# Attention outputs by way of a DRAM scratch instead of a VectorE turn and eight TensorE transposes

## The chip, the cores and the metric

One core of a Trainium2 chip runs the kernel. Its engines are TensorE (PE), VectorE (DVE), ScalarE (ACT), GpSimd (POOL) and SyncE (SP), which here only issues DMAs. The metric is device time in microseconds (us) for one launch; the profile is one execution taken by the hardware profiler.

## The reference

Four sequences of 2048 tokens, 512 features, all in float32:

```python
x = x + attn(layernorm(x))     # 16 heads of 32
x = x + ffn(layernorm(x))

# attn
q = xn @ Wq + bq
k, v = split((xn @ Wdown + bdown) @ Wup + bup)      # latent of 128
q, k = rope(q), rope(k)
att = softmax(einsum('bthd,btgd->bthg', q, k) / sqrt(32))   # over the 16 heads of one token
out = einsum('bthg,btgd->bthd', att, v) @ Wout + bout
# ffn
s = xn2 @ Win + bin                                  # 64 channels
g = sum_h(relu(s * W1 + b1) * W2) + b2               # 16 inner values per channel
out = g @ Wout2 + bout2
```

The attention is between the heads of one token, so tokens never mix, and rotating queries and keys of one token by the same angle leaves their products unchanged; the kernel leaves the rotation out.

## The kernel before, in words

The 8192 tokens are cut into 32 blocks of 256, a block being two tiles of 128 tokens. A matrix product of full precision is made from three passes (`PASSES`): each operand is split into a high part, which ACT rounds, and a low part, which is the rest, and high by high, high by low and low by high are added up in PSUM. So each operand of a product needs a `copy_hi` on ACT and a subtraction (`split_lo`) on DVE before PE may use it.

The work of a block is spread over four steps. In step s, PE works on block s (latent, query, key and value products), on block s-1 (scores, head outputs), on block s-2 (output product) and on block s-3 (feed-forward part). Each engine has its own program, written out by hand: `step(s, par)` in the order in which the engine takes it, called 35 times (the middle as a loop that is unrolled by two); PE, DVE, ACT and POOL close with a `tail`, which does the last of blocks 30 (`e`) and 31 (`f`). The engines meet in semaphores only; `wait_block(engine, signal, per_block, b)` waits until block b has given its counts. All DMAs are issued by SP in program order, on one queue.

On PE a step runs: scores, latent, `x2T_transposes`, query product of tile 0, `ffn_input`, `oT_transposes`, query product of tile 1, key product and value product (both `up_product`), output product of tile 0, `hidden_sums`, output product of tile 1, `xT_transposes`, `ffn_output`, `head_outputs`. The banks of PSUM are shared in time. `ffn_input` writes bank 1, ACT's `ffn_input_biased` reads it into `s_ffn`, and the key product, which writes banks 0 and 1, waits for that (`s_ready` of block s-3, the first live one of its `bank_users`).

The way of the attention outputs, which the change touches: `head_outputs(b)` (line 996) leaves them in banks 6 and 7 with a head's 32 features on partitions and (token, head) along the row. In the next step DVE's `turn_outputs` (line 735) turns 32x32 squares into `o_tok`, tokens on partitions; PE's `oT_transposes` (line 874) makes eight 128x128 transposes to put features on partitions in banks 4 and 5; ACT's `copy_hi` (line 501) writes `oT_hi`, DVE's `split_lo` (line 672) `oT_lo`; then `out_product` (line 983) runs. Right behind its copy of `oT_hi`, ACT makes `s_ffn` (line 582) and the eight `relus` (line 549).

SP's step issues: the load of `x_tok` for block s+2, the load of `x_res` for block s-1, eight copies of `pT` into `p_diag`, four copies of `k_col` into `k_diag`, and the store of block s-3 (`out`). The store waits for DVE's last sum of that block; the two loads of the next step stand right behind it and their own conditions were met long before.

## Time and profile before

| | |
|---|---|
| median of 3 runs | 903.84 us (902.76 to 906.57) |
| profiled execution, own time | 904.36 us |
| its span, first to last instruction | 902.3 us |
| PE busy | 858.3 us, 95% |
| PE weight loads (beside PE) | 727.4 us, 81% |
| DVE busy | 757.8 us, 84% |
| POOL busy | 542.3 us, 60% |
| ACT busy | 529.8 us, 59% |
| granted TensorE clock, mean | 0.986 of full |
| DMA | 80.55 MB, mean 89 GB/s, 29.9% of 16 engines' time |

Busy shares are means over the whole run. A PE row's end is modelled, and rows of one engine overlap by a little, so distances between starts are the better measure. The time of a DMA on SP's timeline is its issue; its landing comes later and stands in a table of its own.

### The profile page before, as it was taken

The page shows a single profiled execution, that of the slowest core. Times are in us where ns is not written, and L with a number is a line of the kernel's source. Part 1 is how long each engine was busy: PE and PEld are TensorE (multiplying, and loading weights), DVE is VectorE, ACT ScalarE, POOL GpSimd, SP SyncE. Part 2 cuts the span into 40 slices and gives each one's busy share as a digit, 9 for nine tenths or more (in the row PEclk, how much of TensorE's full clock was granted, in tenths as well). Part 3 has the DMA queues.
Part 4 walks back from the last instruction along what each step waited for, and adds up shares of the span by engine and source line. Part 5 has one row for each costly group of instructions (what it writes and reads, how often), then busy time and mean ns, then how long its engine had stood idle before and what let it go on. Part 6 is the DMA issues. An engine that isn't in the chain of part 4 may idle for free.

```text
span 902.3 us, 22504 instructions
## 1 busy us (share of the span) xinstructions
PE 858.3 (95%) x8704; PEld 727.4 (81%) x8704; DVE 757.8 (84%) x1165; ACT 529.8 (59%) x1096; POOL 542.3 (60%) x527
## 2 busy tenths in 40 slices
PE   4879999999999999999999999999999999999865
PEld 3668888888888888888888888888888888888654
DVE  4698888899888889988888998888899888888742
ACT  5635565656756565675656566565656656554443
POOL 4577765566566556666655666665566666566330
PEclk9999999999999999999999999999999999999986
DMA  8222332332333133233223323322332332222201
GB/s 250 97 84 81 105 97 50 101 100 85 96 104 94 46 105 105 78 96 105 81 58 105 102 81 96 105 86 54 105 100 82 97 105 81 59 83 77 66 24 46
DMA packets 36110, 80.55 MB, mean 89 GB/s; under 512 B 13424, under 2 KB 13936, under 8 KB 36080
## 3 DMA queue, kind: packets, MB, share of 16 engines
q1 hardware_dynamic: 36080, 80.13, 29.9%
q8 instruction: 21, 0.34, 0.2%
q14 instruction: 9, 0.07, 0.0%
HBM read 38.16 MB, written 16.78 MB: 61 GB/s over the span
## 4 chain that ended last, share of the span: by engine, by line
PE 91%; DVE 4%; ACT 2%; POOL 1%; DMA 0%; issue 0%; ACTq 0%; POOLq 0%
PE ps L983 21%; PE ps L923 19%; PE ps L967 10%; PE ps L874 9%; PE ps L948 7%; PE ps L996 6%; PE ps L893 6%; PE ps L906 5%; PE ps L934 5%; PE ps L1008 3%; ACT h_ffn L549 0%; DVE stats L678 0%; DMA x_tok<-in_L_attn_x_dram 0%; ACT out_tok L512 0%; ACT x_unread L527 0%
## 5 line engine op out<-in xcount | busy, mean ns | idle before, releaser
L397 POOL TENSOR_TENSOR k_col<-k_col,bk_col 128x1024 f32<-128x1024 f32 x32 | 77.2, 2413 | 118.9 <-DVE k_col L689 118.9
L549 ACT ACTIVATE h_ffn<-s_ffn,b_col,w_col 128x256 f32<-128x256 f32 x256 | 129.7, 590 | 2.9
L591 ACT ACTIVATE g_parts<-ps,b_col 64x128 fp32r<-64x128 f32 x64 | 23.2, 363 | 158.8 <-PE ps L948 158.0
L431 POOL TENSOR_TENSOR prob<-prob,p_rsum 128x512 f32<-128x512 f32 x64 | 66.7, 1063 | 64.7 <-DVE p_rsum L752 64.7
L512 ACT ACTIVATE out_tok<-x,shift,rstd 128x512 f32<-128x512 f32 x64 | 48.7, 808 | 67.4 <-POOL shift L391 67.4
L777 DVE TENSOR_TENSOR x<-ps,x_res 128x512 f32<-128x512 f32 x64 | 44.3, 691 | 41.1 <-PE ps L983 40.1
L397 POOL TENSOR_TENSOR v_col<-v_col,bv_col 128x1024 f32<-128x1024 f32 x32 | 77.4, 2419 | 0.0
L397 POOL TENSOR_TENSOR q_col<-q_col,bq_col 128x1024 f32<-128x1024 f32 x32 | 76.0, 2374 | 2.1 <-DVE q_col L689 2.1
L449 POOL TENSOR_TENSOR x1b<-x,bo_row 128x1024 f32<-128x1024 f32 x32 | 76.8, 2400 | 0.0
L441 POOL TENSOR_TENSOR x_res<-x_res,bo_row 128x1024 f32<-128x1024 f32 x32 | 76.7, 2398 | 0.0
L983 PE MATMUL ps<-wo_hi,oT_hi 128*128 128x512 f32 x256 | 74.2, 412 | 1.6 <-DVE oT_lo L672 1.6
L923 PE MATMUL ps<-wq_hi,xT_hi 128*128 128x512 f32 x256 | 74.8, 414 | 0.0
L689 DVE STREAM_TRANSPOSE q_col<-ps 128x512 f32<-128x512 f32 x64 | 68.1, 1064 | 3.4 <-PE ps L923 3.4
L983 PE MATMUL ps<-wo_lo,oT_hi 128*128 128x512 f32 x256 | 70.9, 399 | 0.0
L948 PEld LDWEIGHTS ps<-h_ffn,w_diag 128*64 128x64 f32 x1024 | 57.3, 140 | 15.9 <-issue 10.8
L923 PE MATMUL ps<-wq_hi,xT_lo 128*128 128x512 f32 x256 | 70.1, 395 | 0.0
L923 PE MATMUL ps<-wq_lo,xT_hi 128*128 128x512 f32 x256 | 70.0, 395 | 0.0
L983 PE MATMUL ps<-wo_hi,oT_lo 128*128 128x512 f32 x256 | 70.0, 395 | 0.0
L948 PE MATMUL ps<-h_ffn,w_diag 128*64 128x128 f32 x1024 | 65.4, 282 | 4.1 <-ACT h_ffn L549 2.7
L414 POOL TENSOR_TENSOR neg_mean<-x_sum,minus_over_d 128x2 f32<-128x2 f32 x32 | 8.3, 261 | 99.1 <-ACT x_unread L520 99.1
L996 PE MATMUL ps<-p_diag,v_rows 128*32 128x128 f32 x2048 | 63.7, 277 | 3.4 <-DMA p_diag<-pT 3.4
L996 PEld LDWEIGHTS ps<-p_diag,v_rows 128*32 128x32 f32 x2048 | 55.0, 111 | 14.8 <-issue 14.8
(116 smaller groups left out, 2280.5 us busy)
## 6 DMA issues: line engine op xcount, KB each, us to landing
x_tok<-in_L_attn_x_dram SPq DMA_DIRECT2D x32, 512.0 KB, 4.0
k_diag<-k_col SPq DMA_DIRECT2D x128, 128.0 KB, 2.4
x_res<-in_L_attn_x_dram SPq DMA_DIRECT2D x32, 512.0 KB, 4.7
out_dram<-out_tok SPq DMA_DIRECT2D x32, 512.0 KB, 3.0
p_diag<-pT SPq DMA_DIRECT2D x256, 32.0 KB, 2.0
h_ffn<-in_L_attn_Wq_dram SPq DMA_DIRECT2D x1, 1024.0 KB, 8.1
stage<-in_L_attn_Wout_dram SPq DMA_DIRECT2D x1, 1024.0 KB, 7.1
x1b<-in_L_attn_Wup_dram SPq DMA_DIRECT2D x1, 512.0 KB, 5.9
```

The source lines that it names most:

```text
L397: nc.gpsimd.tensor_tensor(v, v, bias_col[:, :].unsqueeze(1).to_broadcast([P, TILES * 32, H]), ALU.add).then_inc(ready, 1)
L431: nc.gpsimd.tensor_tensor(prob[:, t], prob[:, t], p_rsum[:, t, :].unsqueeze(2).to_broadcast([P, QUAD * R, H]), ALU.mult).then_inc(p_ready, 1)
L441: nc.gpsimd.tensor_tensor(x_res[par][:, :, :], x_res[par][:, :, :], bo_row[:, :].unsqueeze(1).to_broadcast([P, TILES, D]), ALU.add).then_i ...
L449: nc.gpsimd.tensor_tensor(x1b[par][:, :, :], x1[:, :, :], bo2_row[:, :].unsqueeze(1).to_broadcast([P, TILES, D]), ALU.add).then_inc(x1b_re ...
L549: last = nc.scalar.activation(h_ffn[:, n, :], s_ffn[:, :], ACT.Relu, bias=b1_col[:, n:n + 1], scale=w1_col[:, n:n + 1])
L689: nc.vector.transpose(col[:, t].rearrange("p j h -> p h j"), ps[:, bank + t, :].rearrange("p (h d) -> p h d", d=DH)).then_inc(turned, 1)
L874: last = nc.tensor.transpose(ps[:, bank + c // 2, (c % 2) * TOK + t * P:(c % 2) * TOK + t * P + P], src[:, t, c * P:c * P + P], ident[:, :])
L923: last = nc.tensor.matmul(ps[:, BANK_S + t, :], xT[a][:, c, tok], wq[w][:, c, :], start=(n + c == 0), stop=(n == 2 and c == KC - 1))
L948: last = nc.tensor.matmul(ps[M * t:M * t + M, BANK_OT + t, 0:P], w2_diag[:, n, :], h_ffn[:, n, P * t:P * t + P], start=(n == 0), stop=(n = ...
L967: last = nc.tensor.matmul(ps[:, bank + t, :], lat[a][:, P * t:P * t + P], weight[w][:, :, :].rearrange("p h d -> p (h d)"), start=(n == 0) ...
L983: last = nc.tensor.matmul(ps[:, BANK_S + t, :], oT[a][:, c, tok], wo[w][:, c, :], start=(n + c == 0), stop=(n == 2 and c == KC - 1))
L996: last = nc.tensor.matmul(ps[rows, BANK_O + t, :].rearrange("p (c r o h) -> p c r o h", c=C, o=2, h=H)[:, :, pair], v_rows[:, t, quad, pai ...
```

## The change

The turn on DVE, the eight transposes on PE and the subtraction on DVE go. In their place:

- ACT copies the head outputs from PSUM to `o_quad` in SBUF (`outputs_evacuated`, two copies at the end of its step, for block s-1), reordered along the row only.
- SP sends `o_quad` to the scratch `o_dram` in one DMA of 512 KB (issued for block s-1 between the `k_diag` copies and the `out` store), and in the next step, behind `x_res`, fetches it back by four DMAs of 128 KB into `o_heads`, features on partitions, in pieces of 1 KB.
- ACT's `outputs_hi` makes `oT_hi` from `o_heads` in one copy, at the place where `copy_hi` stood; POOL's new `outputs_lo` makes `oT_lo`, between `normalise` and the key bias.
- `out_product` waits for one count of `oT_split` instead of two, and other waits on the removed signals go over to `o_evacuated` or away.

`stage`, the landing place of `Wout`, is replaced by `o_quad` and `o_heads`, so the weight comes in two halves; two bias rows land in `prob`. These run once, at the start. The core of the diff:

```diff
-        o_tok = sb("o_tok", [P, TILES, H, DH])
-        oT = [sb(f"oT_{n}", [P, KC, TOK], F32R) for n in ("hi", "lo")]
+        o_quad = sb("o_quad", [P, QUAD, KC, TILES, DH])
+        o_heads = sb("o_heads", [P, QUAD, KC, TILES, DH])
+        oT = [sb(f"oT_{n}", [P, KC, TILES, QUAD, DH], F32R) for n in ("hi", "lo")]
...
+        o_dram = nc.dram_tensor("o_dram", [P, QUAD * KC * TILES * DH], F32).ap()
...
+        def by_quadrant(turned):
+
+            return turned[:, :, :, :, :].rearrange("p c t q j -> p q (c t) j")
...
+                if live(s - 2):
+                    wait_block(sp, o_moved, 16, s - 2)
+                    wait_block(sp, oT_split, 1, s - 3)
+                    for head in range(QUAD):
+                        sp.dma_start(o_heads[DH * head:DH * head + DH].rearrange("p q c t d -> p q (c t d)"),
+                                     o_dram.rearrange("(q d) (h n) -> h d q n", q=QUAD, h=QUAD)[head]).then_inc(o_in, 16)
...
+                    wait_block(sp, o_evacuated, TILES, s - 1)
+                    wait_block(sp, o_in, 16 * QUAD, s - 2)
+                    sp.dma_start(o_dram, o_quad[:, :, :, :, :].rearrange("p q c t d -> p (q c t d)")).then_inc(o_moved, 16)
...
+            def outputs_lo(b):
+
+                wait_block(pool, o_in, 16 * QUAD, b)
+                wait_block(pool, oT_hi, 1, b)
+                nc.gpsimd.tensor_tensor(by_quadrant(oT[LO]), o_heads[:, :, :, :, :].rearrange("p q c t d -> p q (c t) d"),
+                                        by_quadrant(oT[HI]).bitcast(F32), ALU.subtract).then_inc(oT_split, 1)
...
                     normalise(s - 1)
+                if live(s - 2):
+                    outputs_lo(s - 2)
                 if live(s):
                     add_bias(s, k_turned, k_col, bk_col, k_ready)
...
+            def outputs_evacuated(b):
+
+                if isinstance(b, int) and b == 0:
+                    act.wait_ge(weights_lo, W_O)
+                wait_block(act, o_moved, 16, b - 1)
+                for t in range(TILES):
+                    wait_half(act, o_done, b, t)
+                    nc.scalar.copy(o_quad[:, :, :, t, :].rearrange("p q c j -> p c q j"),
+                                   ps[:, BANK_O + t, :].rearrange("p (j c q) -> p c q j", c=KC, q=QUAD)
+                                   ).then_inc(o_evacuated, 1)
+
+            def outputs_hi(b):
+
+                wait_block(act, o_in, 16 * QUAD, b)
+                wait_block(act, y_done, TILES, b - 1)
+                nc.scalar.copy(by_quadrant(oT[HI]),
+                               o_heads[:, :, :, :, :].rearrange("p q c t d -> p q (c t) d")).then_inc(oT_hi, 1)
...
-                    copy_hi(s - 2, oT_done, oT[HI], oT_hi, BANK_OT)
+                    outputs_hi(s - 2)
                 if live(s - 3):
                     ffn_input_biased(s - 3)
...
                     ln1_square_sums(s + 2, par)
+                if live(s - 1):
+                    outputs_evacuated(s - 1)
...
-            def turn_outputs(b):
-
-                for t in range(TILES):
-                    wait_half(o_done, b, t)
-                    nc.vector.transpose(o_tok[:, t], ps[:, BANK_O + t, :].rearrange("p (j h) -> p h j", h=H)
-                                        ).then_inc(o_turned, 1)
...
-                if live(s - 2):
-                    split_lo(s - 2, oT_hi, oT[HI], oT[LO], oT_split, BANK_OT)
...
-            def oT_transposes(b, *bank_users):
-                wait_block(pe, o_turned, TILES, b)
-                wait_bank(pe, *bank_users)
-                transposes(o_tok[:, :, :, :].rearrange("p t h d -> p t (h d)"), BANK_OT, oT_done)
...
-                wait_block(pe, oT_split, 2, b)
+                wait_block(pe, oT_split, 1, b)
...
-                        last = nc.tensor.matmul(ps[:, BANK_S + t, :], oT[a][:, c, tok], wo[w][:, c, :],
+                        last = nc.tensor.matmul(ps[:, BANK_S + t, :], oT[a][:, c, t].rearrange("p q j -> p (q j)"), wo[w][:, c, :],
...
-                if live(s - 2):
-                    oT_transposes(s - 2, (x2T_split, 2, s - 3))
...
-                oT_transposes(f, (out_summed, TILES, e - 1))
-                x2T_transposes(e, e % 2, (oT_split, 2, f))
+                x2T_transposes(e, e % 2, (out_summed, TILES, e - 1))
```

What moves, in the programs as they are issued. ACT, in the step of block s=5 (`x2T_hi`, `lat_*` and `s_ffn` belong to blocks s-3, s and s-3), from the latent copies to the rectified hidden values, before:

```order
L561 ACTIVATE lat_hi<-ps,bd_col 128x256
L572 COPY lat_v_hi<-lat_hi 128x256
L576 COPY lat_v_lo<-lat_lo 128x256
L501 CAST oT_hi<-ps 128x512 x2
L582 ACTIVATE s_ffn<-ps,bi_col 128x256
L549 ACTIVATE h_ffn<-s_ffn,b_col,w_col 128x256 x8
L591 ACTIVATE g_parts<-ps,b_col 64x128 x2
```

The same place with the change:

```order
L610 ACTIVATE lat_hi<-ps,bd_col 128x256
L621 COPY lat_v_hi<-lat_hi 128x256
L625 COPY lat_v_lo<-lat_lo 128x256
L554 CAST oT_hi<-o_heads 128x4x8x32
L631 ACTIVATE s_ffn<-ps,bi_col 128x256
L598 ACTIVATE h_ffn<-s_ffn,b_col,w_col 128x256 x8
L640 ACTIVATE g_parts<-ps,b_col 64x128 x2
```


The copy of `oT_hi` is one instruction that reads SBUF and waits for the four DMAs (`o_in`); it keeps its place ahead of `s_ffn`, and the two copies from PSUM come in at the end of the step, ahead of the second normalisation (`out_tok`).

PE, same step, from `ffn_input` (`wi`) to the key product (`wk`), before:

```order
L934 MATMUL ps<-x2T_hi,wi_hi 128x256 x4
L934 MATMUL ps<-x2T_hi,wi_lo 128x256 x4
L934 MATMUL ps<-x2T_lo,wi_hi 128x256 x4
L874 MATMUL ps<-ident,o_tok 128x128 x8
L923 MATMUL ps<-wq_hi,xT_hi 128x512 x4
L923 MATMUL ps<-wq_lo,xT_hi 128x512 x4
L923 MATMUL ps<-wq_hi,xT_lo 128x512 x4
L967 MATMUL ps<-wk_hi,lat_hi 128x512
```

The same place with the change:

```order
L972 MATMUL ps<-x2T_hi,wi_hi 128x256 x4
L972 MATMUL ps<-x2T_hi,wi_lo 128x256 x4
L972 MATMUL ps<-x2T_lo,wi_hi 128x256 x4
L961 MATMUL ps<-wq_hi,xT_hi 128x512 x4
L961 MATMUL ps<-wq_lo,xT_hi 128x512 x4
L961 MATMUL ps<-wq_hi,xT_lo 128x512 x4
L1000 MATMUL ps<-wk_hi,lat_hi 128x512
```


The transposes of `o_tok` between `ffn_input` and the second query product are gone; the key product stands right behind that.

SP, one step, from the store of one block to the `k_diag` copies of the next, before:

```order
L321 DMA out_dram<-out_tok 128x1024
L297 DMA x_tok<-in_L_attn_x_dram 128x1024
L301 DMA x_res<-in_L_attn_x_dram 128x1024
L309 DMA p_diag<-pT 16x512 x8
L316 DMA k_diag<-k_col 32x1024 x4
```

The same place with the change:

```order
L331 DMA k_diag<-k_col 32x1024 x4
L337 DMA o_dram<-o_quad 128x1024
L341 DMA out_dram<-out_tok 128x1024
L305 DMA x_tok<-in_L_attn_x_dram 128x1024
L309 DMA x_res<-in_L_attn_x_dram 128x1024
L316 DMA o_heads<-o_dram 32x4x256 x4
L324 DMA p_diag<-pT 16x512 x8
```


The four fetches come in behind `x_res`, ahead of the `p_diag` copies; the write to the scratch stands ahead of the store.

## Rows read from the trace of the kernel before

**Rows 1.** The page: span, PE in 40 slices, chain by engine.
```profile
span 902.3 us, 22504 instructions
...
PE   4879999999999999999999999999999999999865
...
PE 91%; DVE 4%; ACT 2%; POOL 1%; DMA 0%; issue 0%; ACTq 0%; POOLq 0%
```

**Rows 2.** PE timeline, one step: start us, us, engine line op operands, count.
```profile
433.11 1.09 PE L983 MATMUL ps<-wo_hi,oT_hi 128*128 128x512 f32 x4
...
442.69 1.96 PE L996 MATMUL ps<-p_diag,v_rows 128*32 128x128 f32 x64
...
452.96 1.03 PE L874 MATMUL ps<-ident,o_tok 128*128 128x128 f32 x8
453.75 1.17 PE L923 MATMUL ps<-wq_hi,xT_hi 128*128 128x512 f32 x4
...
456.62 0.39 PE L967 MATMUL ps<-wk_hi,lat_hi 128*128 128x512 f32 x1
...
459.42 0.86 PE L983 MATMUL ps<-wo_hi,oT_hi 128*128 128x512 f32 x3
```

**Rows 3.** ScalarE timeline, same step; in brackets: idle before, releaser.
```profile
443.90 0.20 ACT L527 ACTIVATION_READ_ACCUMULATOR x_unread<-x_tok,neg_mean 128x1 f32 x1
445.96 1.52 ACT L512 ACTIVATE out_tok<-x,shift,rstd 128x512 f32<-128x512 f32 x2 [1.86 <-POOL shift L391]
...
453.59 1.07 ACT L501 CAST oT_hi<-ps 128x512 fp32r<-128x512 f32 x2 [0.96 <-PE ps L874]
454.55 0.49 ACT L582 ACTIVATE s_ffn<-ps,bi_col 128x256 f32<-128x256 f32 x1
```

**Rows 4.** Groups by form: count | busy us, mean ns | idle before.
```profile
L449 POOL TENSOR_TENSOR x1b<-x,bo_row 128x1024 f32<-128x1024 f32 x32 | 76.8, 2400 | 0.0
...
L537 ACT CAST wo_hi<-stage 128x2048 fp32r<-128x2048 f32 x1 | 1.9, 1902 | 0.0
```

**Rows 5.** GpSimd timeline, same step.
```profile
453.98 2.09 POOL L431 TENSOR_TENSOR prob<-prob,p_rsum 128x512 f32<-128x512 f32 x2 [1.91 <-DVE p_rsum L752]
```

**Rows 6.** SyncE timeline, same step: DMA issues.
```profile
436.38 2.42 SPq L316 DMA_DIRECT2D k_diag<-k_col  x4
446.93 0.36 SPq L321 DMA_DIRECT2D out_dram<-out_tok  x1
...
448.20 0.33 SPq L301 DMA_DIRECT2D x_res<-in_L_attn_x_dram  x1
```

**Rows 7.** DMA issues: count, KB each, median us from issue to landing.
```profile
k_diag<-k_col SPq DMA_DIRECT2D x128, 128.0 KB, 2.4
x_res<-in_L_attn_x_dram SPq DMA_DIRECT2D x32, 512.0 KB, 4.7
out_dram<-out_tok SPq DMA_DIRECT2D x32, 512.0 KB, 3.0
```

**Rows 8.** Busy time by stretch; last two columns DMA share and GB/s.
```profile
450.90:452.90 2.00, 2.00 (x16) 1.86 (x15) 2.00 (x4) 0.60 (x2) 1.02 (x3) 1.00 0.71 291
...
437.60:440.20 2.60, 2.60 (x18) 2.02 (x15) 1.39 (x3) 2.09 (x4) 0.39 (x1) 1.00 0.85 191
...
3.20:4.30 1.10, 0.00 (x0) 0.00 (x0) 0.00 (x0) 0.15 (x1) 1.10 (x1) 1.00 1.03 338
```

**Rows 9.** PE timeline near the end of the run.
```profile
837.04 1.95 PE L996 MATMUL ps<-p_diag,v_rows 128*32 128x128 f32 x64
...
848.51 1.20 PE L983 MATMUL ps<-wo_hi,oT_hi 128*128 128x512 f32 x4 [1.56 <-DVE oT_lo L672]
...
857.36 1.96 PE L996 MATMUL ps<-p_diag,v_rows 128*32 128x128 f32 x64
...
864.06 1.94 PE L874 MATMUL ps<-ident,out_tok 128*128 128x128 f32 x8 [1.65 <-DVE oT_lo L672]
865.65 2.05 PE L983 MATMUL ps<-wo_hi,oT_hi 128*128 128x512 f32 x4
```

More of the change, by code:

```diff
@@ L141, in preln_block @@
         s_ffn = sb("s_ffn", [P, TOK])
-        stage = sb("stage", [P, KC, D])
         h_ffn = sb("h_ffn", [P, HALF_I, TOK])
@@ L148, in preln_block @@
         wq_raw = h_ffn[:, :, :].rearrange("p i t -> p (i t)").rearrange("p (c n) -> p c n", c=KC)
-        wo_raw = stage[:, :, :]
+        wo_raw = [half[:, :, :, :, :].rearrange("p q c t d -> p (q c t d)").rearrange("p (c n) -> p c n", c=2)
+                  for half in (o_quad, o_heads)]
         wu_raw = x1b[0][:, :, :].rearrange("p t d -> p (t d)").rearrange("p (h two d) -> p h two d", two=2, d=DH)
@@ L153, in preln_block @@
         w2_raw = out_tok[0][:, 0, :]
-        bias_rows = [o_tok[:, 0], o_tok[:, 1], out_tok[1][:, 0, :].rearrange("p (h d) -> p h d", d=DH)]
+        bias_rows = [prob[:, t].rearrange("p n g -> p (n g)").rearrange("p (h d) -> p h d", d=DH)
+                     for t in range(TILES)] + [out_tok[1][:, 0, :].rearrange("p (h d) -> p h d", d=DH)]
         bias_turn = [x1[:, 0, :], x1[:, 1, :], out_tok[1][:, 1, :]]
+        o_dram = nc.dram_tensor("o_dram", [P, QUAD * KC * TILES * DH], F32).ap()
         ps = ctx.enter_context(nc.psum_tensor("ps", [P, 8, 512], F32))
@@ L215, in preln_block @@
         o_done = sem("o_done")
-        o_turned = sem("o_turned")
-        oT_done = sem("oT_done")
+        o_evacuated = sem("o_evacuated")
+        o_moved = sem("o_moved")
+        o_in = sem("o_in")
         oT_hi = sem("oT_hi")
@@ L335, in _ @@
                 sp.dma_start(row, src.to_broadcast([P, H, DH])).then_inc(biases_in, 16)
-            weight_in(3, wo_raw, Wout.rearrange("(c p) n -> p c n", p=P))
+            for half in range(2):
+                weight_in(3, wo_raw[half], Wout.rearrange("(c p) n -> p c n", p=P)[:, 2 * half:2 * half + 2])
             weight_in(4, wi_raw, Win.rearrange("(c p) n -> p c n", p=P))
@@ L362, in weight_parts @@
                     (wv[part][:, :, :], wu_raw[:, :, 1, :]), (wq[part][:, :, :], wq_raw[:, :, :]),
-                    (wo[part][:, :, :], wo_raw[:, :, :]),
+                    (wo[part][:, 0:2, :], wo_raw[0]), (wo[part][:, 2:4, :], wo_raw[1]),
                     (wi[part][:, :, :, :], wi_raw[:, :, :].unsqueeze(2).to_broadcast([P, KC, 2, M])),
                     (w2o[part][:, :], w2_raw[:, :])]
-        WEIGHT_OF = (0, 1, 1, 2, 3, 4, 5)
-        W_D, W_K, W_V, W_Q, W_O, W_I, W_2 = 1, 2, 3, 4, 5, 6, 7
+        WEIGHT_OF = (0, 1, 1, 2, 3, 3, 4, 5)
+        W_D, W_K, W_V, W_Q, W_O, W_I, W_2 = 1, 2, 3, 4, 6, 7, 8
         @block.gpsimd
@@ L484, in tail @@
             def tail(e, f):
+                outputs_lo(f)
                 ln2(f)
@@ L535, in weights_high @@
                 for n, (hi, raw) in list(enumerate(weight_parts(HI)))[first:last]:
-                    act.wait_ge(weights_in[WEIGHT_OF[n]], 32 if WEIGHT_OF[n] == 5 else 16)
+                    act.wait_ge(weights_in[WEIGHT_OF[n]], 32 if WEIGHT_OF[n] in (3, 5) else 16)
                     nc.scalar.copy(hi, raw).then_inc(weights_hi, 1)
@@ L636, in step @@
                     ln1_square_sums(s + 2, par)
+                if live(s - 1):
+                    outputs_evacuated(s - 1)
             def tail(e, f):
                 ln2_apply(e, e % 2)
-                copy_hi(f, oT_done, oT[HI], oT_hi, BANK_OT)
+                outputs_hi(f)
                 copy_hi(e, x2T_done, x2T[HI], x2T_hi, BANK_OT)
@@ L806, in step @@
                     split_lo(s - 3, x2T_hi, x2T[HI], x2T[LO], x2T_split, BANK_OT)
-                if live(s - 2):
-                    turn_outputs(s - 2)
                 if live(s):
@@ L841, in tail @@
             def tail(e, f):
-                turn_outputs(f)
-                split_lo(f, oT_hi, oT[HI], oT[LO], oT_split, BANK_OT)
                 split_lo(e, x2T_hi, x2T[HI], x2T[LO], x2T_split, BANK_OT)
@@ L989, in head_outputs @@
                 wait_block(pe, vrows_turned, TILES, b)
-                wait_bank(pe, (v_turned, TILES, b + 1), (o_turned, TILES, b - 1))
+                wait_bank(pe, (v_turned, TILES, b + 1), (o_evacuated, TILES, b - 1))
                 wait_block(pe, pdiag_in, 16 * R, b)
@@ L1026, in step @@
                 if live(s - 3):
-                    x2T_transposes(s - 3, 1 - par, (out_summed, TILES, s - 4), (oT_split, 2, s - 3))
+                    x2T_transposes(s - 3, 1 - par, (out_summed, TILES, s - 4))
                 if live(s):
@@ L1031, in step @@
                     ffn_input(s - 3, (xT_split, 2, s), (k_turned, TILES, s - 1), (s_ready, 1, s - 4))
-                if live(s - 2):
-                    oT_transposes(s - 2, (x2T_split, 2, s - 3))
                 if live(s):
@@ L1036, in step @@
                     up_product(s, lat, lat_split, wk, BANK_XT, k_done, (s_ready, 1, s - 3), (xT_split, 2, s))
-                    up_product(s, lat_v_rows, latv_split, wv, BANK_O, v_done, (o_turned, TILES, s - 2), (v_turned, TILES, s - 1))
+                    up_product(s, lat_v_rows, latv_split, wv, BANK_O, v_done, (o_evacuated, TILES, s - 2), (v_turned, TILES, s - 1))
                 if live(s - 2):
@@ L1040, in step @@
                 if live(s - 3):
-                    hidden_sums(s - 3, (oT_split, 2, s - 2))
+                    hidden_sums(s - 3)
                 if live(s - 2):
@@ L1046, in step @@
                 if live(s - 3):
-                    ffn_output(s - 3, (oT_split, 2, s - 2))
+                    ffn_output(s - 3)
                 if live(s - 1):
```

1 line of the change is left out of this document (removed).

## The prediction

> **What bounds the kernel now.** I read the page's chain and slices first: 91% of the path that ended last is TensorE (PE), and PE's slices are full from the fourth to the 37th of 40 [rows 1]. The reader should see there that PE is the limit over the whole run but for its two ends. Then the PE timeline of one step [rows 2]: from the head outputs at 442.69 to the next output product at 459.42 there is no gap, and the period, taken from one output product (433.11) to the next, is 26.3 us. So PE instructions that go away give their time back as long as the next product's data are there. What I look for next is therefore the moment at which each product's data come in; I take that from the timelines of ScalarE (ACT), GpSimd (POOL) and SyncE (SP) [rows 3, 5, 6].
>
> **What goes.** Eight transposes of `o_tok` leave PE: they began at 452.96 and the query product behind them at 453.75 [rows 2], so 0.79 us a step. Steps 2 to 31 have PE full, 30 x 0.79 = 23.7 us less. VectorE (DVE) loses the turn and two subtractions; it is nowhere on the 91%, so that counts as nothing by itself, but DVE now reaches the softmax sums earlier, so that POOL's normalising, which ended at 453.98 + 2.09 = 456.07 [rows 5], can only come earlier. If that cover were gone it would cost nothing before 456.1 either, as will be seen.
>
> **What comes, in the order of one block's way.** The frame is the step of rows 2; block b's head outputs end at 442.69 + 1.96 = 444.65.
> *ScalarE to SBUF.* ACT had just finished its square sums (443.90 + 0.20) and waited for POOL until 445.96 [rows 3]: the two copies stand in a hole. A PSUM copy of 512 columns costs about half of the 1.07 us that two took at 453.59 [rows 3], so the second one ends at about 445.25, 0.7 us ahead of ACT's next work. Cost nothing; if a copy took over 0.9 us it would begin to delay the second normalisation, whose transposes PE reaches within the next 3 us.
> *To DRAM.* SP stands idle there: `out` goes at 446.93 [rows 6]. The write is issued at about 445.4. It has the shape of the `out` store, 3.0 us to landing [rows 7], so it has landed at 448.4. `out`, `x_tok` and `x_res` follow at their old times, since SP reaches `out` before its data do.
> *Back.* The four reads stand behind `x_res` (448.20) on SP [rows 6], so the first goes at about 448.55; issues of that size cost 2.42 / 4 = 0.6 us [rows 6], and the last goes at 450.4. Alone it would land 2.4 us later like `k_diag` [rows 7], at 452.8. But it isn't alone: `out`, `x_tok` and `x_res`, 0.5 MB each, are ahead of it on the same queue. That they stand in line is in the rows: `out`, first of the three, takes 3.0 us to landing, `x_res`, last of them, 4.7 [rows 7]. So `x_res` lands at 452.9, and 0.52 MB of reads come behind it. Bounds for those: 338 GB/s, a stretch that held a load in 512-byte pieces, 1.55 us; 291 GB/s, the `x_res` part of this burst, 1.8 us; 191 GB/s, `k_diag`, which like the reads fills 32 partitions per transfer, 2.7 us [rows 8]. The reads share the source with the second and the target with the third, in pieces of 1 KB; I take the middle of the ends, 2.1 us, and 0.1 us for what the extra write leaves in the line. All outputs are back at about 455.1.
> *High part on ScalarE.* One copy of 1024 columns: between half of the 1.90 us for 2048 [rows 4] and the 1.07 us of the two it replaces [rows 3], 1.0 us. Before, ACT could start this at 453.59.
> *What is queued behind that wait.* Next on ACT is `s_ffn` (0.49 us, at 454.55 [rows 3]). PE's key product may not start before it: it writes the bank that `s_ffn` reads, and waits for `s_ready` of the same step. Before, `s_ffn` was through at 455.04 and the product began at 456.62, so 1.6 us of slack. Now PE is there 0.79 earlier, at 455.83, and `s_ffn` ends at 455.1 + 1.0 + 0.49 = 456.6, with 0.1 us of hand-overs 456.7: **PE waits 0.85 us a step**, more than the 0.79 that it saved. The point from which this starts is an arrival at 455.83 - 1.59 = 454.24.
> *Low part on GpSimd.* One subtraction of 128x1024: 2.4 us as the other ones of that size [rows 4], from 456.1 to 458.5. The output product is due at 459.42 - 0.79 + 0.85 = 459.5: hidden, by 1.0 us. POOL's key bias behind it waits for DVE's turn of that same late key product, so it loses nothing.
> *Which steps.* Only steps 4 to 29 have all three transfers ahead of the reads: 26 x 0.85 = 22.1 us. In steps 2, 3 (no store yet) and 30, 31 (no further `x_tok`) one 0.5 MB transfer less is in line, 1.55 us at 338 GB/s, and I count no wait.
>
> **The two ends.** Blocks 30 and 31 have no long row of products to cover the round trip. Without a line at the queue it is, after the head outputs: copy 0.6, hand-over 0.15, write 3.0, three issues 1.8, last read 2.4, high part 1.0, low part 2.4, hand-over 0.1: 11.45 us. Block 30: 837.04 + 1.95 + 11.45 = 850.4, where the output product had begun at 848.51 [rows 9]: +1.9. Block 31: 857.36 + 1.96 + 11.45 = 870.8 against 865.65 [rows 9]: +5.1. PE is also slower after a longer idle stretch: after a wait of 1.65 us at 864.06 eight transposes took 1.94 us (1.03 in rows 2), and the four products at 865.65 took 2.05 us, against 1.20 at 848.51 [rows 9]. At 850.4 PE will now have been idle about 4.5 us; two of three passes at that rate are 2 x 0.85 = 1.7. In the last block that price is paid already. Ends: 8.7 us.
>
> **The sum.** The profiled execution took 904.36 us (span 902.3 [rows 1] and 2.06 around it): 904.36 - 23.7 + 22.1 + 8.7 = 911.5. The median of the runs is 0.5 us lower, so 911.0.
>
> **Rivals.**
> *The reads don't wait in line (faster).* If each transfer costs only its own latency, the outputs are back at 452.8, before 454.24, PE never waits, and the time is 911 - 22.1 = 889; arrivals up to 454.6 give up to 899. For it: SP issues the last read at 450.4, with more than 3 us left. Against it: the 4.7 against 3.0 [rows 7]. The Trainium skill, DMA: Bandwidth & Descriptors (Anatomy of one DMA), gives about 2.0 us plus bytes over 436 GB/s for one DMA, a fit on the GpSimd path: by it a write would be 3.2 and a read 2.3 us, close to [rows 7], and this rival would hold. The same page (Queues, rings and completion order) says that a DMA engine consumes a ring's descriptors in ring order, which speaks for the forecast; the trace agrees with 4.7 against 3.0.
> *The reads are as slow as `k_diag`, and the write delays the burst (slower still).* 2.7 us of reads, and 0.4 us by which a later write pushes `out`, `x_tok` and `x_res`: arrival 456.0 or later, 1.75 us of waiting a step, 911 + 26 x 0.9 = 934. For it: 191 GB/s for a target of the same kind. Against it: both ends of `k_diag` lie in the same 32 partitions; here only one does.
> *GpSimd becomes the bound.* It decides only when the subtraction takes over 3.4 us, since 1.0 us hides it; every 0.1 us beyond is 2.6 us in all. Against it: 2.4 us in 32 such instructions [rows 4]. Part of the case above.
>
> **How the numbers follow.** Forecast (waiting of 0.4 to 1.5 us a step, 900 to 928) 0.60; reads in time 0.27; slower still 0.13. About 0.5% is what a measurement of this kernel can tell from no change. Below 899.3 lies the first rival, 0.27; within 899.3 to 908.4 a waiting of about 0.4 to 0.75, 0.22; above it 0.51. The forecast's own range is 903 to 919; the range to hold 8 times in 10 reaches to the first rival's low end and to the forecast's upper bound, 890 to 928.
>
> **What would show it.** In the profile of the changed kernel: PE's query products back to back; a wait of PE's key product on ACT's `s_ffn`, some 0.85 us, 26 times, and none on the low part; ACT's high part waiting for `o_heads`, which lands 2 us behind `x_res`; a step period of 26.2 to 26.6 us where 25.6 is PE's own work; a first output product of the last block some 5 us later after the head outputs. Wrong would be: `o_heads` landing before 454.2 in this frame (the first rival), PE waiting on POOL instead, or the copies out of PSUM taking over 0.9 us so that the second normalisation comes late.

## The result, and the profile after

| | before | after |
|---|---|---|
| median (range) | 905.21 us (902.76 to 907.44) | 951.0 us (938.98 to 954.04) |
| profiled execution, span | 904.36, 902.3 us | 952.04, 950.2 us |
| granted TensorE clock, mean | 0.986 | 0.967 |

The ratio is 1.046, 95% interval 1.036 to 1.057: slower, on the side that was forecast, and by far more than forecast (911, range 890 to 928). One of the four runs after (954.04 us) counts as slow, and the ratio leaves it out.

The page of the changed kernel: span, PE and granted clock in 40 slices, the chain by engine and by line [rows 1 had PE at 91% of it].
```profile
span 950.2 us, 22253 instructions
...
PE   4879999899899989999999999999999989999645
...
PEclk9999999999999999999999999999999999999766
...
PE 44%; DMA 20%; DVE 15%; issue 8%; SPq 8%; ACT 3%; POOL 1%; DVEq 0%; ACTq 0%; POOLq 0%
PE ps L1015 20%; DMA o_heads<-o_dram 18%; PE ps L1000 11%; PE ps L986 7%; SPq L316 4%; DVE stats L729 4%; DVE out_tok L833 3%; DVE xT_lo L723 3%; PE ps L961 2%; DVE x L821 2%; DMA o_dram<-o_quad 2%; ACT s_ffn L631 1%; SPq L309 1%; SPq L341 1%; SPq L305 1%
```
PE was the path; now it holds under half of it, and one transfer, the fetch of `o_heads`, holds 18%. The waits of the run say where that transfer is waited for (us in total, times, longest):
```profile
ACT oT_hi L554 <- DMA o_heads<-o_dram: 140.5, 32, 6.8
...
PE ps L1000 <- ACT s_ffn L631: 46.4, 28, 4.0
...
PE ps L1015 <- POOL oT_lo L460: 12.1, 2, 6.7
```
L1000 is the key product: it waits 28 times for ACT's `s_ffn`, 1.66 us on the mean. The timelines of one step show the chain. PE, then ACT, then POOL, then SP; these rows stand 7.24 us before those of [rows 2, 3, 5, 6], by the head outputs' start:
```profile
435.45 1.95 PE L1028 MATMUL ps<-p_diag,v_rows 128*32 128x128 f32 x64
...
447.65 1.10 PE L961 MATMUL ps<-wq_hi,xT_lo 128*128 128x512 f32 x4
...
450.48 0.50 PE L1000 MATMUL ps<-wk_hi,lat_hi 128*128 128x512 f32 x1 [1.73 <-ACT s_ffn L631]
...
453.38 1.09 PE L1015 MATMUL ps<-wo_hi,oT_hi 128*128 128x512 f32 x4
```
```profile
436.75 1.31 ACT L546 COPY o_quad<-ps 128x512 f32<-128x512 f32 x2
438.66 1.52 ACT L561 ACTIVATE out_tok<-x,shift,rstd 128x512 f32<-128x512 f32 x2 [0.60 <-POOL shift L412]
...
449.01 1.04 ACT L554 CAST oT_hi<-o_heads 128x1024 fp32r<-128x1024 f32 x1 [4.69 <-DMA o_heads<-o_dram]
449.96 0.47 ACT L631 ACTIVATE s_ffn<-ps,bi_col 128x256 f32<-128x256 f32 x1
```
```profile
450.13 2.40 POOL L460 TENSOR_TENSOR oT_lo<-o_heads,oT_hi 128x1024 fp32r<-128x1024 f32 x1 [2.38 <-ACT oT_hi L554]
```
```profile
438.17 0.35 SPq L337 DMA_DIRECT2D o_dram<-o_quad  x1
439.72 0.37 SPq L341 DMA_DIRECT2D out_dram<-out_tok  x1
440.65 0.35 SPq L305 DMA_DIRECT2D x_tok<-in_L_attn_x_dram  x1
441.28 0.34 SPq L309 DMA_DIRECT2D x_res<-in_L_attn_x_dram  x1
441.82 1.75 SPq L316 DMA_DIRECT2D o_heads<-o_dram  x4
```
The copies out of PSUM stand in ACT's hole. The last fetch is issued by 443.57 and ACT waits for it until 449.01, with `s_ffn` and so PE's key product behind. The low part on POOL ends in time for the output product at 453.38, which shows no wait. The landings, as in [rows 7]:
```profile
x_tok<-in_L_attn_x_dram SPq DMA_DIRECT2D x32, 512.0 KB, 4.3
...
x_res<-in_L_attn_x_dram SPq DMA_DIRECT2D x32, 512.0 KB, 5.5
o_dram<-o_quad SPq DMA_DIRECT2D x32, 512.0 KB, 2.6
o_heads<-o_dram SPq DMA_DIRECT2D x128, 128.0 KB, 5.3
out_dram<-out_tok SPq DMA_DIRECT2D x32, 512.0 KB, 3.0
```
`x_res` takes 5.5 us where it took 4.7. PE near the end, for [rows 9]:
```profile
888.61 2.07 PE L1015 MATMUL ps<-wo_hi,oT_hi 128*128 128x512 f32 x4 [5.43 <-POOL oT_lo L460]
...
899.74 1.95 PE L1028 MATMUL ps<-p_diag,v_rows 128*32 128x128 f32 x64
...
913.10 2.07 PE L1015 MATMUL ps<-wo_hi,oT_hi 128*128 128x512 f32 x4 [6.71 <-POOL oT_lo L460]
```
**Where the 47.9 us of span came in**, by the starts of the head outputs on PE: up to those of block 0, 0.5 us; from there to those of block 30, 822.8 us where 787.5 were, +35.3; from block 30's to block 31's, 26.8 where 20.3 were, +6.5; from there to the end +5.5. So the steps in the middle cost three times what the ends do.

### The profile page after: what moved, and what is told of

It reads as the page before. It is cut to its first block, busy times and chain, and to the rows that moved or that the text cites. A ratio compares the mean times of both kernels' runs of the same rounds, so it can differ in the third digit from the quotient of the medians.

```text
span 950.2 us, 22253 instructions
## 1 busy us (share of the span) xinstructions
PE 850.1 (89%) x8448; PEld 706.1 (74%) x8448; DVE 693.5 (73%) x1038; ACT 562.8 (59%) x1129; POOL 618.7 (65%) x559
## 4 chain that ended last, share of the span: by engine, by line
PE 44%; DMA 20%; DVE 15%; issue 8%; SPq 8%; ACT 3%; POOL 1%; DVEq 0%; ACTq 0%; POOLq 0%
PE ps L1015 20%; DMA o_heads<-o_dram 18%; PE ps L1000 11%; PE ps L986 7%; SPq L316 4%; DVE stats L729 4%; DVE out_tok L833 3%; DVE xT_lo L723 3%; PE ps L961 2%; DVE x L821 2%; DMA o_dram<-o_quad 2%; ACT s_ffn L631 1%; SPq L309 1%; SPq L341 1%; SPq L305 1%
## 5 line engine op out<-in xcount | busy, mean ns | idle before, releaser
L740 DVE STREAM_TRANSPOSE k_col<-ps 128x512 f32<-128x512 f32 x64 | 64.3, 1070 | 83.7 <-PE ps L1000 83.7
L460 POOL TENSOR_TENSOR oT_lo<-o_heads,oT_hi 128x1024 fp32r<-128x1024 f32 x32 | 76.5, 2392 | 69.4 <-ACT oT_hi L554 69.4
L554 ACT CAST oT_hi<-o_heads 128x1024 fp32r<-128x1024 f32 x32 | 33.5, 1045 | 140.5 <-DMA o_heads<-o_dram 140.5
L961 PE MATMUL ps<-wq_hi,xT_hi 128*128 128x512 f32 x256 | 72.5, 405 | 0.0
L1000 PE MATMUL ps<-wk_hi,lat_hi 128*128 128x512 f32 x64 | 29.3, 457 | 47.7 <-ACT s_ffn L631 46.4
```

The lines of the kernel that those rows point to most:

```text
L460: nc.gpsimd.tensor_tensor(by_quadrant(oT[LO]), o_heads[:, :, :, :, :].rearrange("p q c t d -> p q (c t) d"), by_quadrant(oT[HI]).bitcast(F ...
L740: nc.vector.transpose(col[:, t].rearrange("p j h -> p h j"), ps[:, bank + t, :].rearrange("p (h d) -> p h d", d=DH)).then_inc(turned, 1)
L961: last = nc.tensor.matmul(ps[:, BANK_S + t, :], xT[a][:, c, tok], wq[w][:, c, :], start=(n + c == 0), stop=(n == 2 and c == KC - 1))
L1000: last = nc.tensor.matmul(ps[:, bank + t, :], lat[a][:, P * t:P * t + P], weight[w][:, :, :].rearrange("p h d -> p (h d)"), start=(n == 0) ...
```

## The experiments

Theory A, after the result: o_heads comes late since it stands behind two loads on SP's queue, and PE pays through ACT's order. Theory C: the fetch is slow in itself, in small pieces, wherever it stands. The letters of the expectations hold within each of them. "Arrival" below is the start of ACT's high part after the start of the head outputs of the same block, median over blocks 1 to 30; the kernel before was at 10.9 there (ACT's own pace). The prediction's threshold, 454.24 in the frame of rows 2, is 11.55 in this measure. "Wait" is PE's, in total, on what is named; on the rows that name `s_ffn`, 11.3 to 14.3 us on `oT_lo` in blocks 30 and 31 come on top. The median step goes from block 0's head outputs to block 30's. Times are medians of the runs, all else is of the one profiled execution.

| kernel | x_res, o_heads land (us) | arrival | PE's wait, us, times | median step | time | ratio to before, 95% |
|---|---|---|---|---|---|---|
| before | 4.7, none | | | 26.32 | 905.2 | |
| after | 5.5, 5.3 | 13.13 | 46.4, 28 on s_ffn | 27.16 | 951.0 | 1.036 to 1.057 |
| e1_sffn_first | 6.0, 5.3 | 13.16 | 47.1, 29 on oT_lo (13.1 at the ends) | 26.53 | 940.1 | 1.033 to 1.042 |
| e2_fetch_first | 5.3, 3.0 | 10.40 | 11.9, 2 on oT_lo (ends) | 25.46 | 892.0 | 0.981 to 0.988 |
| e3_both | 5.3, 3.0 | 10.94 | 13.9, 3 on oT_lo (ends) | 25.46 | 890.5 | 0.979 to 0.986 |
| e4_rows_4k | 6.2, 5.3 | 13.36 | 52.9, 29 on s_ffn | 27.38 | 964.5 | 1.058 to 1.071 |
| e5_between | 5.0, 4.4 | 11.84 | 10.7, 14 on s_ffn | 25.78 | 907.2 | 0.999 to 1.003 |
| e6_small_write | 5.7, 5.4 | 13.41 | 51.4, 29 on s_ffn | 27.42 | 957.6 | 1.053 to 1.059 |
| e7_small_fetch | 5.6, 4.2 | 11.97 | 10.8, 17 on s_ffn | 25.94 | 909.8 | 1.003 to 1.008 |
| e8_both_small | 5.2, 3.9 | 11.56 | 6.6, 7 on s_ffn | 25.56 | 903.7 | 0.995 to 0.998 |
| e9_one_fetch | 5.1, 5.9 | 12.15 | 15.2, 20 on s_ffn | 26.13 | 910.9 | 1.003 to 1.008 |
| e10_four_wide | 5.1, 4.3 | 12.07 | 9.7, 20 on s_ffn | 26.05 | 910.7 | 1.003 to 1.008 |
| e11_first_one | 5.5, 4.2 | 10.91 | 11.6, 2 on oT_lo (ends) | 25.46 | 890.6 | 0.981 to 0.986 |

**e1: s_ffn ahead of the copy on ACT.**
```diff
+                if live(s - 3):
+                    ffn_input_biased(s - 3)
                 if live(s - 2):
                     outputs_hi(s - 2)
                 if live(s - 3):
-                    ffn_input_biased(s - 3)
                     relus(s - 3)
```


> Edit: on ScalarE s_ffn goes ahead of the copy oT_hi, everything else as in the changed kernel. Theory A (late arrival of o_heads, and its place ahead of s_ffn on ScalarE): the key product no longer waits (46.4 us over 28 steps before); the wait moves to the first output product, which needs o_heads + 1.0 us high part + 2.4 us low part, about 1.1 us a step in place of 1.66, so some 0.6 x 28 = 17 us less plus part of what the slow clock cost: 925 to 937 us. Theory B (ScalarE's order doesn't matter, since the output product stands right behind and waits for the same arrival): 945 to 955 us, the same total wait on the output product.

940.1 us. The key product's wait is gone and most of it stands elsewhere, on PE's output product (34.0 us of these in the steps, where 46.4 stood; 13.1 in blocks 30 and 31):
```profile
PE ps L1016 <- POOL oT_lo L460: 47.1, 29, 6.7
```
So ACT's order only chose which product waits. With the arrival at 13.2, the high part (1.05) and the low part (2.39) end at 16.6 us, and the output product is due 2.8 us after a key product at 13.1, at 15.9. Of the cover of 1.0 us that the prediction counted for the low part, 0.85 us exists only while the key product is itself held up. The figure fell between the two theories' ranges.

**e2: the fetches ahead of the loads on SP; e3: this and e1.**
```diff
             def step(s, par):
+                if live(s - 2):
+                    wait_block(sp, o_moved, 16, s - 2)
+                    wait_block(sp, oT_split, 1, s - 3)
+                    for head in range(QUAD):
+                        sp.dma_start(o_heads[DH * head:DH * head + DH].rearrange("p q c t d -> p q (c t d)"),
+                                     o_dram.rearrange("(q d) (h n) -> h d q n", q=QUAD, h=QUAD)[head]).then_inc(o_in, 16)
                 if live(s + 2):
...
                     sp.dma_start(x_res[1 - par][:, :, :], x_blocks[s - 1]).then_inc(xres_in[1 - par], 16)
-                if live(s - 2):
...
```


> Edit: on SyncE the four fetches of o_heads go ahead of the loads of x_tok and x_res, everything else as in the changed kernel. Theory A (the fetches stand in line behind 1 MB of loads): o_heads lands 2.4 to 3 us after its last issue, some 3 us earlier; the key product's wait vanishes, PE's step is 25.6 us, time 952 - 46 - 12 = 890 to 898 us. Theory C (the round trip through DRAM is slow by itself, pieces of 1 KB into 32 partitions, a read right behind the write): o_heads still lands over 4 us after its first issue and half of the wait or more stays: 915 to 940 us.

> Both edits together: fetches ahead of the loads, and s_ffn ahead of oT_hi on ScalarE. Theory A: the same as with the fetches ahead alone, within 4 us, 888 to 898 us, since no wait is left for the order on ScalarE to move; it is then below the kernel before the change by 0.5 to 1.8%. Theory C: 905 to 925 us.

892.0 and 890.5 us, both within what A expected, and both faster than the kernel before, by less than 2% but with intervals that stay below 1. In e2 nothing but the order of DMAs on one queue differs from the changed kernel, and 59 us go. Its landings, and the waits on PE over the run:
```profile
x_res<-in_L_attn_x_dram SPq DMA_DIRECT2D x32, 512.0 KB, 5.3
...
o_heads<-o_dram SPq DMA_DIRECT2D x128, 128.0 KB, 3.0
```
```profile
PE ps L912 <- ACT xn L561: 12.2, 2, 10.9
PE ps L1015 <- POOL oT_lo L460: 11.9, 2, 7.1
```
The two on `oT_lo` are those of blocks 30 and 31. The step is 25.46 us, 0.86 less than before: the transposes' price. SP now stands until the write has landed and issues `x_tok` and `x_res` some 2.4 us later; no engine waits for them in the steps. This rules out that the fetch is too slow wherever it stands. It doesn't say what the fetch costs behind the loads, which is what the prediction had to size.

**e4: rows of 4 KB instead of pieces of 1 KB.**
```diff
-                        sp.dma_start(o_heads[DH * head:DH * head + DH].rearrange("p q c t d -> p q (c t d)"),
-                                     o_dram.rearrange("(q d) (h n) -> h d q n", q=QUAD, h=QUAD)[head]).then_inc(o_in, 16)
+                        sp.dma_start(o_heads[DH * head:DH * head + DH].rearrange("p q c t d -> p (q c t d)"),
+                                     o_dram[DH * head:DH * head + DH]).then_inc(o_in, 16)
```


> Edit: the four fetches read whole rows of 4 KB of the scratch instead of 1 KB pieces of four rows (same bytes, same place in the line; the features of the attention output come out in a wrong order, that is what is changed in the computation). Theory A (line at the queue): o_heads lands behind x_res as before, at most 0.7 us earlier, time 925 to 952 us. Theory C (pieces of 1 KB are the price): x_res and o_heads land 2 us earlier, no wait, 890 to 905 us.

964.5 us (two runs), slower than the changed kernel and outside both ranges. The small pieces are not the price. What this form keeps is that each of the four transfers fills 32 partitions.

**e5: the fetches between the two loads** (`x_tok`, fetches, `x_res`).

> One load ahead of the fetches instead of two: SyncE issues x_tok, then the four o_heads fetches, then x_res. Nothing else changes. Theory A (the fetch pays for the bytes that are issued ahead of it, load by load): x_tok alone lands some 4.3 us after its issue at 440.65 us of the changed kernel's step, the fetches 2.1 us behind it, so about 447.0 instead of 449.0, which is at or under the point (447.3) from which the key product waits. o_heads then lands 3.6 to 4.4 us after its issue (5.3 in the changed kernel, 3.0 with nothing ahead), the listed wait of the key product on s_ffn falls from 46.4 us to under 10, and the time is 890 to 905 us. Theory B (the fetch shares the engines with whatever loads are under way, ahead or behind): half the gain at most, o_heads over 4.6 us, time 915 to 940.

907.2 us, just above A's range; o_heads 4.4 us, the wait 10.7 us (under 10 expected). One load ahead costs about a quarter of what two cost: the wait starts only from a threshold, and 11.84 is near it.

**e6: the write small; e7: the fetches small; e8: both.** In the loop, e6, then e7 (e8 has the first, and of the second one quad with 64 of its 256 columns):
```diff
-                    sp.dma_start(o_dram, o_quad[:, :, :, :, :].rearrange("p q c t d -> p (q c t d)")).then_inc(o_moved, 16)
+                    width = QUAD * KC * TILES * DH // (1 if isinstance(s, int) else 8)
+                    sp.dma_start(o_dram[:, 0:width],
+                                 o_quad[:, :, :, :, :].rearrange("p q c t d -> p (q c t d)")[:, 0:width]).then_inc(o_moved, 16)
```
```diff
-                        sp.dma_start(o_heads[DH * head:DH * head + DH].rearrange("p q c t d -> p q (c t d)"),
-                                     o_dram.rearrange("(q d) (h n) -> h d q n", q=QUAD, h=QUAD)[head]).then_inc(o_in, 16)
+                        quads = slice(0, QUAD if isinstance(s, int) else 1)
+                        sp.dma_start(o_heads[DH * head:DH * head + DH].rearrange("p q c t d -> p q (c t d)")[:, quads],
+                                     o_dram.rearrange("(q d) (h n) -> h d q n", q=QUAD, h=QUAD)[head][:, quads]).then_inc(o_in, 16)
```


> The order of the changed kernel, but in the steady loop the write to the scratch carries an eighth of its columns (64 KB instead of 512), so that the fetches read old data in the rest and the output is not the reference's. It tells whether the added write is what lengthens the landing of x_res (4.7 us before, 5.5 in the changed kernel) and the wait behind it. Theory A (the loads are lengthened by the fetches that are issued behind them, not by the write, which has landed 2.6 us after its issue): x_res stays at 5.2 to 5.8 us, o_heads at 5.0 to 5.5, the wait of the key product at 35 to 50 us, time 935 to 953. Rival W (the write and the out block behind it still hold the engines when the loads are issued): x_res returns to 4.7 to 4.9, the arrival comes 0.6 to 0.8 us sooner, each of some 28 waits shrinks by that, and the time is 915 to 930.

> The order of the changed kernel, but in the steady loop each of the four fetches brings a quarter of its bytes (128 KB in all instead of 512), so that three quarters of o_heads are old and the output is not the reference's. The fetches stand behind the loads as before. Theory A with the loads lengthened by the fetches: x_res lands in 4.7 to 5.0 us again, o_heads right behind it (under 1 us, not 2.2), some 447.0 to 447.5 in the changed kernel's step, so that the wait of the key product all but goes (under 12 us of 46.4) and the time is 892 to 908. Rival Q (a fetch costs its turn in the queue whatever its size): o_heads still lands over 5 us after its issue and the time stays above 935.

> The order of the changed kernel, with both of the added transfers made small in the steady loop: the write carries 64 KB instead of 512, and each of the four fetches 8 KB (128 rows of 256 B in all) instead of 128 KB. The count of transfers, their places in the queue and every wait stay; most of o_heads is old, so the output is not the reference's. With only the write small x_res landed in 5.7 us, with only the fetches at a quarter in 5.6, and in the kernel before the change in 4.7. Theory B (bytes: write and fetches each take a part of the engines' time, and either alone is enough to fill the gaps): with both small x_res returns to 4.6 to 5.0 us, o_heads lands at most 0.5 us behind it, the key product's wait all but goes (under 6 us of 46.4), and the time is 888 to 900. Theory N (the number of transfers in line sets it, not their bytes): x_res stays at 5.3 or more, the wait is at the 10 us of the small fetches, and the time is 900 to 912.

The small form holds in the loop only, for 24 of the 32 blocks; the first and last blocks move their full size, so the totals in the table mix the two. In blocks 6 to 27, which all have the small form, the key product waits 37.4 us in e6 (38.0 in the changed kernel), 4.1 us in e7 and not at all in e8.

With the write at an eighth nothing gets better (957.6 us, its interval overlaps that of the changed kernel): the write does not delay the burst. With the fetches at a quarter the wait falls from 46.4 to 10.8 us (909.8 us, just above the range): their bytes are the cost. But `x_res` still takes 5.5 us to landing in blocks 6 to 27 (mean; 5.7 in the changed kernel), against the expectation that it falls back. With both small the time of 903.7 us lies in N's range, and 5.2 for `x_res` and 6.6 us of waiting lie between the theories; but these waits all stand in blocks 1 to 5, 28 and 29. In blocks 6 to 27 there is none, as B expected, and `x_res` lands 5.0 us after its issue, against 4.9 before.

**e9: one fetch over 128 partitions; e10: four over 128 partitions each.** What stands in place of the four fetches in e9, then in e10, then e10's load of Wout (the waits' counts follow the number of DMAs):
```diff
+                    sp.dma_start(o_heads.rearrange("p q c t d -> p q (c t d)"),
+                                 o_dram.rearrange("(q x) (h n) -> (x h) q n", q=QUAD, h=QUAD)).then_inc(o_in, 16)
```
```diff
+                    for quad in range(QUAD):
+                        sp.dma_start(o_heads.rearrange("p q c t d -> p q (c t d)")[:, quad],
+                                     o_dram.rearrange("(q d) (h n) -> q (d h) n", q=QUAD, h=QUAD)[quad]).then_inc(o_in, 16)
...
-            for half in range(2):
-                weight_in(3, wo_raw[half], Wout.rearrange("(c p) n -> p c n", p=P)[:, 2 * half:2 * half + 2])
+            for c in range(KC):
+                weight_in(3, wo_raw[c // 2][:, c % 2], Wout.rearrange("(c h d) n -> c d h n", c=KC, h=QUAD)[c])
```


> The order of the changed kernel, but the block comes back by one transfer of 512 KB over all 128 partitions in pieces of 1 KB, in place of four of 128 KB over 32 partitions each; the rows come in another order, so that the output is not the reference's. SyncE issues one instruction (some 0.35 us) instead of four (1.75 us). Theory A (the bytes behind the loads): the fetch still lands some 2 us behind x_res, the arrival moves by less than 0.5 us, the key product's wait is 30 to 50 us and the time 935 to 955. Theory N (the four transfers, each over 32 partitions, are what is slow): x_res falls to 5.0 us or less, o_heads comes 1 us or more sooner, and the time is 895 to 920.

> The order of the changed kernel and four fetches of 128 KB in pieces of 1 KB as there, but each fetch brings one quarter of the columns into all 128 partitions, in place of one head's features into 32 partitions; the rows of Wout are loaded once in the matching order, so that the result stays the same. One transfer over 128 partitions had o_heads in 12.15 us after the head outputs (13.13 in the changed kernel) and 910.9 us. Theory S (the 32 partitions that one transfer writes are what makes its pieces slow): the four wide ones arrive like the one, within 0.3 us, the wait of the key product is 10 to 22 us of 46.4, and the time is 905 to 918. Theory C (four transfers in line instead of one): the arrival stays at 12.8 or later, the wait at 35 us or more, and the time is 935 to 955.

910.9 and 910.7 us: 40 us less than the changed kernel, with the same bytes, the same pieces of 1 KB and the same place behind the two loads. e10 has even the same count and size of transfers. e9 came out as N expected but for `x_res` (arrival 1.0 us sooner, `x_res` at 5.1 where 5.0 or less was expected), which leaves two things in which it differs: one transfer for four, and 128 partitions for 32. e10 tells them apart: it arrives like e9, as S expected, and its wait is just under S's 10 to 22 us:
```profile
PE ps L1000 <- ACT s_ffn L631: 9.7, 20, 1.2
```
So it is the 32 partitions that each transfer fills, and not the number of transfers. e10's transfers also read whole rows of the scratch, one behind the other; so do e4's, which fill 32 partitions and are no faster, so it isn't the order of the source either. The last stretch of the burst shows the difference. Busy time by stretch, last columns granted clock, share of the DMA engines and GB/s (by the packets that start in the stretch, so that a share can pass 1); the changed kernel (5 us and more after `x_tok`'s issue), then e10 (4 us and more):
```profile
445.65:446.65 1.00, 1.00 (x7) 0.86 (x6) 0.88 (x1) 0.00 (x0) 0.97 (x1) 1.00 1.16 200
446.65:447.65 1.00, 1.00 (x6) 0.77 (x5) 0.71 (x1) 0.00 (x0) 1.00 (x2) 1.00 0.73 134
447.65:448.65 1.00, 1.00 (x5) 0.56 (x3) 0.71 (x1) 0.00 (x0) 0.11 (x1) 1.00 0.12 34
```
```profile
450.29:451.29 1.00, 1.00 (x10) 1.00 (x9) 0.97 (x2) 0.00 (x0) 0.42 (x2) 1.00 0.99 385
451.29:452.29 1.00, 1.00 (x8) 0.91 (x7) 1.00 (x2) 0.00 (x0) 0.65 (x1) 1.00 1.04 364
452.29:453.29 1.00, 1.00 (x5) 0.78 (x5) 0.77 (x2) 0.00 (x0) 1.00 (x2) 1.00 0.20 67
```
From 5 to 6 us after `x_tok`'s issue, the first row of the one and the second of the other, the DMA engines are busy in both, and move 200 GB/s in the one and 364 in the other. This step shows it at its clearest: over twenty steps of the loop the means there are 269 GB/s at a share of 1.10, and 320 at 0.92. The Trainium skill, SBUF — State Buffer (Door 1: The DMA port swizzle), says that a transfer's bandwidth follows from how many of 16 ports its partitions reach, 8 for partitions 0 to 31 and 16 for all 128, with 189 and 328 GB/s measured at 1 MiB; the trace agrees in kind, with 200 against 364. That it is the ports and not the number of partitions no run here can tell.

**e11: e3 with one fetch.**

> The version put together from what the runs showed: the fetch ahead of both loads on SyncE, s_ffn ahead of the copy of o_heads on ScalarE, and one fetch over 128 partitions (rows of Wout loaded once in the matching order). With the first two edits and four fetches the kernel took 890.5 us at 25.46 us a step, and there no wait on o_heads was left but at the ends (13.9 us in three waits). Theory A (PE-bound in the steps): the steps stay at 25.4 to 25.5 us, the fetch lands some 0.3 to 1.0 us sooner, which shows only in blocks 30 and 31, and the time is 887 to 891. Rival: without the fetches' spread the loads behind them land at other times and the kernel falls to under 885, or the load of Wout by rows costs more than it gives and it is over 892.

890.6 us, the same as e3 within the noise, as A expected. The steps stay at 25.46: with the fetch in time PE is the bound again, and a quicker fetch has nothing to give. e2, e3 and e11 beat both kernels, the one before by 1.6 to 1.7%.

## Why the prediction was wrong

**Right.** The transposes gave back 0.86 us in the median step (26.32 to 25.46 in e2) and 24.0 us over the 30 steps to block 30's head outputs, where 23.7 was counted. The copies out of PSUM cost nothing: two took 1.31 us in the hole. The write landed in 2.6 us (3.0 counted), and the loads were issued at their old places (`x_res` 5.50 us after the head outputs, 5.51 before). The bound was named where it came in: PE's key product on ACT's `s_ffn`, behind the high part, behind the fetch. The threshold of 11.55 in this measure was low by 0.1 to 0.3: in the 28 steps that wait, the arrival less the wait is 11.65 to 11.88 us. The low part on POOL took 2.39 us and held up PE at the ends only.

**The step that failed** is the price of the reads in the line, in "Back": "I take the middle of the ends, 2.1 us, and 0.1 us for what the extra write leaves in the line. All outputs are back at about 455.1." Landings in us after the start of the head outputs, means over blocks 6 to 27:

| | `x_res` | last read | behind `x_res` |
|---|---|---|---|
| forecast | 10.2, and 0.1 for the write | 12.4 | 2.1 |
| before | 10.55 | | |
| after | 11.37 | 13.45 | 2.1 |
| e6, write at an eighth | 11.30 | 13.43 | 2.1 |
| e10, reads over 128 partitions | 10.63 | 12.01 | 1.4 |

The reads landed 2.1 us behind `x_res`, but `x_res` itself, for which 0.1 us was counted, landed 0.8 us later than before, though the reads are issued behind it. It isn't the write (e6). So the reads cost the line 2.9 us, and 2.2 were counted. That is beyond even the upper bound (2.7), which came from the row of `k_diag`, the one that fills 32 partitions per transfer [rows 8]. The prediction had that row, said what it shares with the reads, and went to the middle because only one side of the reads is narrow. e10 shows that the narrow target decides: over 128 partitions the same bytes cost 1.5 us (0.1 and 1.4), near the lower bound of 1.55. That the 2.1 came out behind `x_res` is luck, since it stands for neither kind. Another 0.3 us is the start of the sum: 452.9 is 10.2 after the head outputs, a single step's issue and a median landing, and the mean before was 10.55. It is by chance, too, that e10 took 910.7 us where 911 was forecast: its waits in the steps are 9.7 us, not 22.1.

The 0.85 us became 1.66, in 28 steps rather than 26: 46.4 us for 22.1. **What was left out** is what a wait costs PE beyond itself. Less its wait, a step at full clock that has one is 0.2 to 0.4 us longer than the 25.46 of e2, and four steps lost the clock and are 1.8 us longer. Those four had waits of 1.83, 2.38, 2.90 and 3.99 us, while steps with waits of 2.36 and 2.88 us kept the clock, so the length of the wait alone does not decide. Two of the four, then one at full clock. Busy time by stretch, from head outputs to head outputs: PE, PE's weight loads, DVE, ACT, POOL, granted clock, DMA share, GB/s:
```profile
127.59:156.65 29.06, 27.23 (x266) 22.63 (x265) 21.53 (x33) 17.31 (x36) 18.98 (x18) 0.94 0.42 119
156.65:186.30 29.65, 27.27 (x265) 22.66 (x264) 21.40 (x33) 17.32 (x36) 18.99 (x18) 0.94 0.40 116
532.00:559.00 27.00, 25.77 (x264) 21.42 (x264) 21.36 (x32) 16.10 (x35) 18.89 (x17) 1.00 0.45 126
```
In all that is 13.0 us: the 30 steps took 822.8 us where those of e2 took 763.4, and 46.4 of the difference are waits. The prediction priced such slowness for the end of the run and for no step in the middle. Where the 0.2 to 0.4 us come from at full clock stays open.

**The ends** cost 6.5 and 5.5 us, 12.0 where 8.7 was counted. Block 31 was near (5.1 for 5.5). For block 30, +1.9 and 1.7 for the clock became 6.5: its output product waited 5.43 us and ran its three passes at half rate. This price stays in every variant (11.3 to 14.3 us of waits).

**The sum again**, with the measured terms: 904.36 - 24.0 + 46.4 + 13.0 + 12.0 + 0.5 (before block 0's head outputs) = 952.3, for 952.04 measured. The split of the middle goes by e2's steps, so its parts add up by how they are made.

**The rivals.** The nearest was "slower still" (934): the first half of it, reads as slow as `k_diag`, is what happened (2.9 us for 2.7); the burst was delayed too, but by the reads and not by the write (e6). That the reads do not wait in line is refuted by e2: 3.0 us to landing ahead of the loads, 5.3 behind them. What the Trainium skill, DMA: Bandwidth & Descriptors (Queues, rings and completion order) says of ring order agrees with that. By the fit of the Trainium skill, DMA: Bandwidth & Descriptors (Anatomy of one DMA), 2.0 us plus bytes over 436 GB/s on the GpSimd path, a read would be 2.3 us, as an estimate; behind 1 MB of loads it took 5.3. GpSimd as the bound did not come, except where e1 put the wait there.

## What to carry to other kernels

A transfer that the critical path waits for goes ahead of bulk loads that nobody needs soon: one exchange of lines on SP was worth 59 us of 951, and turned a loss into a gain of 1.6%. Where a new transfer fills part of the partitions, its price is that of a row with the same number of partitions (here 2.9 us, 2.7 by that row), not the middle between it and wider ones. And where the sum stands near a threshold, as the arrival did here with 0.85 us, each further microsecond counts in every step, with the restart of the waiting engine on top.
